# Masks written by ScalarE into PSUM under the scores, layer 0 sums by node over two tiles, and a first chunk of stage three ahead of its boundary

## The edit

Stage four: `lift`, `mark_absent` and the marker matmuls are gone. ScalarE writes `Relu(-STEEP * gl_sb)` into the PSUM pair of a group (`seed`), the score matmuls accumulate on it (q now has the opposite sign), and VectorE subtracts the pair from the table. Group 3's scores come after the matmul that spreads the maximum, and the ELU of a step comes before its last exponential. Stage two: the transposed weights of two tiles are kept whole (`qT` and `wsb1`), each 128 x 128 block of them is the stationary operand, the features are the moving one, and both tiles and the self features are accumulated in PSUM before one VectorE addition; so the sums stand by node, and stage three's turning (`turn_sums`) is gone. Stage three: the statistics of chunks 0 and 1 and the normalisation of chunk 0 are before the stage boundary, and q's projection has a PSUM pair of its own.

```diff
@@ stage four, VectorE @@
             def mask(t, v, g):
...
                 dve.wait_ge(s_ready, t * NSG + g + 1)
-                if g < LIFT:
-                    dve.wait_ge(lifted, t * LIFT + g + 1)
                 V.tensor_tensor(twos(v, a, n).rearrange("p k d i -> p k i d"),
+                                gl_sb[:, v, a * P:(a + n) * P].rearrange("p (k i d) -> p k i d", d=P, i=2),
                                 score_bank(g)[:, 0:n * P].rearrange("p (k i d) -> p k i d", d=P, i=2),
-                                gl_sb[:, v, a * P:(a + n) * P].rearrange("p (k i d) -> p k i d", d=P, i=2),
-                                ALU.add).then_inc(masked, 1)
-
-            def lift(t, v, turn, g):
-
-                part = gl_sb[:, v, SG[g][0] * P:(SG[g][0] + SG[g][1]) * P]
...
-                V.scalar_tensor_tensor(out=part, in0=part, scalar=STEEP, in1=part, op0=ALU.mult, op1=ALU.min).then_inc(lifted, 1)
+                                ALU.subtract).then_inc(masked, 1)
@@ stage four, ScalarE @@
-            def mark_absent(t, v, turn):
...
-                nc.scalar.activation(absent[:, v % 2, LIFTED:], gl_sb[:, v, LIFTED:NT * P], ACT.Relu, scale=-STEEP).then_inc(absent_ready, 1)
+            def seed(t, v, turn, g):
+
+                a, n = SG[g][0], min(SG[g][1], NT - SG[g][0])
                 act.wait_ge(gl[v], turn * 16 + 16)
+                act.wait_ge(masked, t * NSG + g + 1)
+                nc.scalar.activation(score_bank(g)[:, 0:n * P], gl_sb[:, v, a * P:(a + n) * P], ACT.Relu,
+                                     scale=-STEEP).then_inc(seeded, 1)
...
             def act_step(t, v, turn):
+                def next_seed(g):
+                    if live(t + 1):
+                        seed(t + 1, (v + 1) % RING, turn + (v + 1) // RING, g)
+
+                if live(t):
+                    seed(t, v, turn, 2)
+                    seed(t, v, turn, 3)
                 if live(t - 1):
                     w, s = (v - 1) % RING, t - 1
                     act.wait_ge(mb_ready, s + 1)
                     act.wait_ge(sub_done, s * NSG + NSG)
                     nc.scalar.copy(mbc[:, w % 2, :], ps(7)[:, 0:P]).then_inc(mbc_ready, 1)
-                    for g, (a, n) in enumerate(SG):
+                for g, (a, n) in enumerate(SG):
+                    if g == NSG - 1 and live(t - 3):
+                        elu(t - 3, (v - 3) % 2)
+                    if live(t - 1):
                         act.wait_ge(sub_done, 2 * NSG + s * NSG + g + 1)
                         part = sm[:, w, a * P:(a + n) * P]
                         nc.scalar.activation(part, part, ACT.Exp).then_inc(exp_done, 1)
...
+                    if g < 2:
+                        next_seed(g)
@@ stage four, TensorE @@
             def scores(t, v, g):
                 a, n = SG[g]
-                if g == LIFT:
-                    pe.wait_ge(absent_ready, t + 1)
-                pe.wait_ge(masked, t * NSG + g + 1)
-                for b, e in ((0, 4), (4, min(n, NT - a))):
-                    if g >= LIFT:
-                        T.matmul(score_bank(g)[:, b * P:e * P], minus_b[:], absent[:, v % 2, (a + b) * P:(a + e) * P],
-                                 start=True, stop=False, skip_group_check=True)
-                    for j in range(b, e):
-                        ins = T.matmul(score_bank(g)[:, j * P:(j + 1) * P], kT[:, (a + j) * P:(a + j + 1) * P],
-                                       qT[:, bass.ds(t * P, P)], start=g < LIFT, stop=True, skip_group_check=True)
+                pe.wait_ge(seeded, t * NSG + g + 1)
+                for j in range(min(n, NT - a)):
+                    ins = T.matmul(score_bank(g)[:, j * P:(j + 1) * P], kT[:, (a + j) * P:(a + j + 1) * P],
+                                   qT[:, bass.ds(t * P, P)], start=False, stop=True, skip_group_check=True)
                 ins.then_inc(s_ready, 1)
...
                 if now:
                     scores(t, v, 2)
-                    scores(t, v, 3)
                 if before:
...
                     T.matmul(ps(7)[:, 0:P], ones[:], diag[:], start=True, stop=True).then_inc(mb_ready, 1)
+                if now:
+                    scores(t, v, 3)
@@ stage two, TensorE and VectorE @@
+TURNS = (((0, 1), (2, 3), (4, 5), (6,)), ((0, 1), (2, 3), (4, 5), (6,)))
+SUMS = ((None, 0, 1, 2), (3, 4, 5, 6))
+ADDS = (((4, 5), (6, None)), ((0, 1), (2, 3)))
...
-            def pe_product(s, w, j):
...
-                T.matmul(ps(6 + at)[:, 0:n], hvb[:, w, :], wsb[:, at, 0:n], start=True, stop=True).then_inc(l0_mm, 1)
-
-            def turn_sums(d):
...
-                    ins = T.transpose(pair(0)[:, j * P:(j + 1) * P], kT[:, a:a + P], ident[:])
...
+            def pe_sum(q, j, parts, first=False):
...
+                pe.wait_ge(l0_add, NPC + 2 + NPC * q + max(j - 1, 0))
+                for s, w in parts:
+                    pe.wait_ge(l0_ev, 2 + NPC * s + j + 1)
+                for h in range(k):
+                    cols = slice((a + h) * P, (a + h + 1) * P)
+                    to = ps(6 + j % 2)[:, h * P:(h + 1) * P]
+                    if first:
+                        T.matmul(to, hT[:, cols], wts[:, WS_, :], start=True, stop=False, skip_group_check=True)
+                    for n, (s, w) in enumerate(parts):
+                        ins = T.matmul(to, wsb[w][:, cols], hv[:, bass.ds(s, 1), :].rearrange("p t f -> p (t f)"),
+                                       start=n == 0 and not first, stop=n == len(parts) - 1, skip_group_check=True)
+                ins.then_inc(l0_mm, 1)
...
-            def dve_piece(s, w, j):
...
-                V.tensor_tensor(kT[:, cols], kT[:, cols], ps(6 + at)[:, 0:n * P], ALU.add).then_inc(l0_add, 1)
+            def add_sum(q, j, first=False):
...
+                    V.tensor_tensor(flat, flat, part, ALU.add).then_inc(l0_add, 1)
@@ stage three @@
-            def dve_last_tile():
+            def dve_last_tile(q):
 
                 for j in range(NPC):
-                    dve_piece(NT - 1, 0, j)
-                    if j == 2:
+                    add_sum(q, j)
+                    if j == 3:
+                        dve.wait_ge(l0_add, NPC + 2 + NPC * q + 2)
                         statistics(0)
+                    if j == NPC - 2:
+                        inverse(0)
+                dve.wait_ge(l0_add, NPC + 2 + NPC * q + 3)
+                statistics(1)
...
-                if d + 2 < NC:
-                    turn_sums(d + 2)
                 pe.wait_ge(hc_ready, d + 1)
...
-                pe.wait_ge(proj_a, d * 2 + 1)
-                across(2, WQ_, q_mm)
+                across(0, WQ_, q_mm)
...
+            normalise_chunk(0)
             end_stage(pool, 2)
```

More of the change, by code:

```diff
@@ L468, in _, with normalise_chunk @@
                 start_slow(pool)
[L470 to L473, removed]
+            def normalise_chunk(d):
                 pool.wait_ge(ln_done, d + 1)
@@ L481, in _ @@
                 pool.tensor_tensor(xn[:, d % 2, :, :], xn[:, d % 2, :, :], shift, ALU.add).then_inc(xn_ready, 1)
+            normalise_chunk(0)
+            end_stage(pool, 2)
+            pool.memset(vals[:, :, D:D + 1], 1.0)
+            pool.memset(gl_sb[:, :, NT * P:NTP * P], -FLOOR).then_inc(pad_ready, 1)
+            for d in range(1, NC):
+                normalise_chunk(d)
             end_stage(pool, 3)
@@ L623, in act_tile @@
                         if isinstance(t, int) and t == 0 and j == 7:
-                            act_self(0, 4)
                             take_windows(3, 5)
[L626 to L633, removed]
+                        if p is not None and j % 2 == 1:
+                            for piece in TURNS[v][j // 2]:
+                                act_piece(t - 1, 1 - v, piece, p)
                 act_features(0, 3)
@@ L714, in act_step @@
                         nc.scalar.activation(part, part, ACT.Exp).then_inc(exp_done, 1)
[L715 to L726, removed]
+                    if g < 2:
+                        next_seed(g)
+            act.wait_ge(primed, 1)
+            seed(0, 0, 0, 0)
+            seed(0, 0, 0, 1)
             for t in range(LOOP_FROM):
@@ L855, in statistics @@
                 flat = xs[:, tiles(d), :].rearrange("p t f -> p (t f)")
-                dve.wait_ge(r_turned, d + 1)
-                V.scalar_tensor_tensor(out=flat, in0=pair(0)[:, 0:CW], scalar=0.0, in1=flat, op0=ALU.max,
+                V.scalar_tensor_tensor(out=flat, in0=kT[:, d * CW:(d + 1) * CW], scalar=0.0, in1=flat, op0=ALU.max,
                                        op1=ALU.add).then_inc(ln_step, 1)
@@ L902, in quad @@
                     V.tensor_tensor(block(0), along(F_KEY, KEYS), table(key_tab, KEYS), ALU.is_equal).then_inc(onehot, 1)
-                    for j in pieces:
-                        dve_piece(t - 2, v, j)
+                    early, late = ADDS[v][u] if p is not None else (None, None)
+                    if early is not None:
+                        add_sum(p, early, first)
```

(164 more changed lines are left out.)

118 lines of the change are left out of this document (48 added, 70 removed).

## What the kernel has to compute

```python
h = relu(layernorm(x))
# layer 0: weighted sum over the edges of every node
self_features = h @ W_S.T + b_S
neighbour     = h[dst] @ W_N.T + b_N
agg           = segment_sum(neighbour * exp(-edge_weight)[:, None], src)
x = x + relu(self_features + agg)
# layer 1: attention over the edges
h = relu(layernorm(x))
q, k, v = h @ Wq + bq, h @ Wk + bk, h @ Wv + bv
logits = sum(q[dst] * k[src], -1) / sqrt(128)
alpha  = softmax of logits over the edges of each dst
x = x + elu(segment_sum(alpha[:, None] * v[src], dst) + h @ Ws + bs)
```

## Where the time went without the edit

| | |
|---|---|
| median of three runs | 850.38 us (849.42 to 850.85) |
| profiled execution: its own time, its span | 843.88 us, 842.1 us |
| busy share of the span: TensorE, VectorE, ScalarE, GpSimd | 90%, 88%, 59%, 30% |
| mean granted TensorE clock | 0.988 |
| chain that ended last: TensorE, VectorE, ScalarE | 72%, 12%, 5% |

### One profiled run, no edit

One profiled execution on the slowest core, in us unless ns is written; L12 is line 12 of the kernel. 1 busy time (PEld: TensorE's weight loads), 2 busy tenths in 40 slices (PEclk: granted clock), 3 DMA queues, 4 the chain that ended last, 5 costly groups with the idle time before them and its releaser, 6 DMA issues.

```text
span 842.1 us, 22919 instructions
## 1 busy us (share of the span) xinstructions
PE 759.0 (90%) x8798; PEld 654.6 (78%) x8798; DVE 742.9 (88%) x914; ACT 494.8 (59%) x1013; POOL 255.0 (30%) x206
## 2 busy tenths in 40 slices
PE   0278999999999999999998688899999999999996
PEld 0166777777777777777775467899999999999996
DVE  6785999999999999999994548999999999999971
ACT  4879667677676776776774251535545544545534
POOL 4772000000000000000000320655665765765756
PEclk9999999999999999999999799999999999999999
DMA  9821223123132132131131612223343342342400
GB/s 261 264 78 80 81 92 144 78 107 126 78 126 107 78 138 95 78 156 78 78 156 79 249 66 79 79 81 100 146 162 94 149 162 93 150 162 92 152 7 11
DMA packets 17661, 96.63 MB, mean 115 GB/s; under 512 B 2610, under 2 KB 8860, under 8 KB 11100
## 3 DMA queue, kind: packets, MB, share of 16 engines
q1 hardware_dynamic: 14572, 90.02, 28.1%
q0 software_dynamic: 3056, 6.17, 2.9%
HBM read 51.55 MB, written 44.63 MB: 114 GB/s over the span
## 4 chain that ended last, share of the span: by engine, by line
PE 72%; DVE 12%; issue 10%; ACT 5%; DMA 1%; DVEq 1%; POOL 0%; POOLq 0%; ACTq 0%; PEldq 0%; PEld 0%
PE bank L1303 18%; PE bank L1292 16%; PE bank L1131 14%; PE bank L1121 6%; PE bank L1160 5%; DVE oh_key L908 5%; PE bank L1158 5%; DVE kT L845 3%; PE bank L1289 3%; PE bank L1255 2%; ACT kT L550 1%; PE bank L1260 1%; PE bank L1098 1%; DVE junk L755 1%; ACT qT L539 1%
## 5 line engine op out<-in xcount | busy, mean ns | idle before, releaser
L489 POOL TENSOR_TENSOR sm<-sm,mbc 128x768 f32<-128x768 f32 x100 | 174.3, 1776 | 98.0 <-ACT mbc L710 98.0
L1131 PE MATMUL bank<-wsb,hvb 128*128 128x512 f32 (+1 forms) x350 | 165.2, 577 | 13.7 <-DVE kT L845 12.5
L1158 PE MATMUL bank<-oh_key,oh_lo 128*128 128x100 bf16 x1600 | 170.5, 208 | 1.9 <-ACT wst L614 1.9
L1160 PE MATMUL bank<-oh_key,oh_lo 128*128 128x50 bf16 x3200 | 170.8, 187 | 0.0
L1160 PEld LDWEIGHTS bank<-oh_key,oh_lo 128*128 128x128 bf16 x3200 | 163.8, 97 | 1.1
L1292 PE MATMUL bank<-qT,kT 128*128 (+1 forms) x1250 | 161.4, 278 | 1.2 <-DVEq L180 1.2
L1158 PEld LDWEIGHTS bank<-oh_key,oh_lo 128*128 128x128 bf16 x1600 | 155.8, 97 | 7.7 <-issue 5.5
L1292 PEld LDWEIGHTS bank<-qT,kT 128*128 128x128 f32 x1250 | 157.6, 195 | 3.9 <-DVEq L180 1.3
L1303 PE MATMUL bank<-vals,sm 128*128 128x129 f32 x1250 | 155.0, 281 | 0.0
L1303 PEld LDWEIGHTS bank<-vals,sm 128*128 128x128 f32 x1250 | 151.0, 196 | 0.1
L596 ACT COPY wsb<-bank 128x512 f32<-128x512 f32 (+1 forms) x175 | 88.0, 553 | 106.5 <-PE bank L1121 106.5
(11 more groups left out here) (125 smaller groups left out, 740.8 us busy)
## 6 DMA issues: line engine op xcount, KB each, us to landing
gt<-gst SPq DMA_DIRECT2D x25, 1600.0 KB, 5.6
gl_sb<-gt SPq DMA_DIRECT2D x25, 1600.0 KB, 6.7
records<-rec SPq DMA_DIRECT2D x1, 2015.0 KB, 8.2
out<-res SPq DMA_DIRECT2D x24, 64.0 KB, 1.5
src_i<-in_src SPq DMA_DIRECT2D x1, 403.0 KB, 5.8
w_in<-in_edge_weight SPq DMA_DIRECT2D x1, 403.0 KB, 6.3
dst_i<-in_dst SPq DMA_DIRECT2D x1, 403.0 KB, 6.8
dstn_i<-in_dst_next SPq DMA_DIRECT2D x1, 403.0 KB, 7.1
```

Source lines behind the costliest of these rows:

```text
L489: pool.tensor_tensor(part, part, top, ALU.subtract).then_inc(sub_done, 1)
L1131: T.matmul(ps(6 + at)[:, 0:n], hvb[:, w, :], wsb[:, at, 0:n], start=True, stop=True).then_inc(l0_mm, 1)
L1158: T.matmul(cells, lo, oh_key[:, u, m, 0:2 * KEYS, i], start=True, stop=False, skip_group_check=True)
L1160: ins = T.matmul(cells[:, KEYS:2 * KEYS], lo, oh_key[:, u, m, (1 + w) * KEYS:(2 + w) * KEYS, i], start=False, stop=w == 2, skip_group_chec ...
```

## Measured

Faster: a run takes 3.1% less time than it did.

The kernel after takes 824.96 us (median of four runs, 822.52 to 826.23), the kernel before 850.62 us beside it. The ratio is 0.9693 with a 95% interval of 0.967 to 0.9716: 25.7 us less, 24.2 to 28.1 by the interval. The forecast was 818 us with a range of 802 to 836.

The account below looks back on a forecast made before the run. TensorE was taken to bound stages two and four, latency stage three. Minus 21 (stage four), minus 5 (two) and minus 8 (three) sum to minus 34; with a little held back for stage two's tail, 818 us, range 802 to 836.

Parts of the forecast that it names:

- 25 us off for the markers: Stage four: the marker matmuls leave TensorE's stream, 31.8 us in the profile, counted as 25 of some 34 us.
- the loop through the seeds: Stage four: seed, scores, maximum, subtraction, exponential and next seed come close to the new step; 4 us given back.
- minus 21 us: Stage four's total: 25 us off for the marker matmuls, 4 us given back for the loop through the seeds.
- stops being a second limit: Stage four: VectorE, busy 276.4 of 305 us, loses its lifts, 81.1 us, and no longer limits beside TensorE.
- the case that each step exposes a mask and a seed: Stage four: scores wait about 2 us a step, TensorE stalls 50 us, time about 862 us; chance of slower 0.06.
- minus 5 us: Stage two: products cost TensorE about the same; half of VectorE's additions go, with most of TensorE's 9.6 us wait.
- minus 8 us forecast: Stage three, called latency: no turning, an early first chunk and q's own pair together take 8 us off.

## Review

### Why the prediction was right, and where it was wrong

**The main cause: stage four lost 0.88 us a step, 22 us in all, because TensorE's marker matmuls and a wait of TensorE for a mask of VectorE left the step together.** With the new stage four alone on the old stages one to three the kernel took 830.32 us against 852.57, 22.2 us less, and the step fell from 12.69 to 11.81 us, as in the full change. The prediction took 25 us off for the markers, gave 4 us back for the loop through the seeds, and so had minus 21 us. The size was right, in part by luck. Putting four marker matmuls of zeros a step back into the kernel after brought the step to 12.50 us and the time to 840.5 us: the markers are worth 0.69 us a step, 17 us, not the 1 us that 25 us over 25 steps come to. Nothing had to be given back. The other 0.19 us, nearly 5 us in all, were TensorE's wait for a mask (3.5 us in 20 steps before, none after), and no term of the prediction had them.

**Taking out the markers alone gave only a third of it, since part of their time lay beside that wait.** Taking the markers out of the kernel before and leaving the lifts gave 845.6 us, 7.0 us less, with a step of 12.41 us. In the kernel before, VectorE makes the mask of group 1 after it has taken up the maximum that TensorE transposes; in the kernel after, the masks of groups 0 and 1 both come ahead of it. VectorE's timeline before and after:

```profile
648.18 0.29 DVE L1014 TENSOR_REDUCE mcol<-bank 128x1 f32<-128x128 f32 x1 [0.49 <-PE bank L1313]
...
648.80 0.96 DVE L991 TENSOR_TENSOR sm<-bank,gl_sb 128x768 f32<-128x768 f32 x1
```

```profile
647.57 1.81 DVE L994 TENSOR_TENSOR sm<-gl_sb,bank 128x768 f32<-128x768 f32 x2
651.45 0.29 DVE L1010 TENSOR_REDUCE mcol<-bank 128x1 f32<-128x128 f32 x1 [2.07 <-PE bank L1280]
```

From the transpose over this mask to group 3's part of TensorE's program is 1.95 us, both before (647.87 to 649.82) and with the markers taken out (652.55 to 654.50). Two of the four markers lie within it, so without these two TensorE mostly waits longer, 8.2 us in 20 steps instead of 3.5. With the path gone and the zeros in the markers' place the kernel took 840.5 us, 4.5 us less than with the old stage four on the same new stages one to three (845.02). So 7.0 and 4.5 us alone are 22.2 together. The prediction said that VectorE without its 81 us of lifts "stops being a second limit", and put no time on it. What waited was a path through both engines, with VectorE idle 0.49 us just before the mask. The lifts left and the mask moved into the place of one of them in the same edit; no run moves the mask with the lifts kept, so how much of the gain needed the lifts gone is not shown.

**The seeds behind the exponentials cost nothing in the steady step.** The prediction gave 4 us back for a loop of seed, scores, maximum, subtraction, exponential and next seed, and named 862 us for the case that each step exposes a mask and a seed. After, TensorE waits for no seed between 540 and 790 us, and is busy for all 250. A seed takes 824 ns, an exponential 901 ns, and ScalarE had the room: 182 us of 285.

**Stage two: the sign fits, the gain was larger, and the limiting engine was another.** The prediction held TensorE for the bound, with VectorE close behind, and gave minus 5 us. The windows of stage two before and after, 300 to 400 us:

```profile
300.00:400.00 100.00, 96.93 (x1492) 76.00 (x1489) 99.45 (x110) 70.05 (x154) 0.00 (x0) 1.00 0.25 102
```

```profile
300.00:400.00 100.00, 98.41 (x1737) 97.60 (x1736) 88.93 (x87) 70.23 (x150) 0.00 (x0) 1.00 0.24 98
```

VectorE was busy 99.45 us of 100 before, TensorE 96.93; after it is TensorE with 98.41. From 100 to 440 us the profile lists no wait of VectorE before and 41 us of waits for TensorE after. The products cost TensorE about the same, as the prediction said: 144.6 us before and 142.5 after in that window. From the first to the last one-hot matmul the time fell from 395.5 to 385.7 us, and the tail behind it grew from 15.5 to 18.8 us. That is 6.5 us less, or about 9 against the two traces of the old stage two that have the gap in stage one. The new stages one to three with the old stage four took 7.5 us off, and the traces place all of that in stage two.

**The step that failed: stage three, minus 8 us forecast, plus 0.5 us measured.** The prediction's three reasons were the turning that is gone, the early first chunk and q's own PSUM pair. Together they came to nothing. TensorE's timeline of one chunk, before and after, shows why the turning and q's own PSUM pair gave none:

```profile
481.09 0.71 PE L1266 MATMUL bank<-ident,xn 128*128 128x128 f32 x5
481.64 0.71 PE L1138 MATMUL bank<-ident,kT 128*128 128x128 f32 x5
482.60 1.35 PE L1255 MATMUL bank<-hc,wts 128*128 128x512 f32 x4 [0.25 <-ACT hc L691]
...
487.19 0.71 PE L1266 MATMUL bank<-ident,xn 128*128 128x128 f32 x5
```

```profile
481.96 0.71 PE L1236 MATMUL bank<-ident,xn 128*128 128x128 f32 x5
483.46 1.35 PE L1225 MATMUL bank<-hc,wts 128*128 128x512 f32 x4 [0.79 <-ACT hc L676]
...
488.06 0.71 PE L1236 MATMUL bank<-ident,xn 128*128 128x128 f32 x5
```

The turning of the sums (`ident,kT`, 0.55 us) stood in the time in which TensorE waits for ScalarE's relu anyway; without it TensorE waits 0.79 us instead of 0.25. A chunk takes 6.10 us before (481.09 to 487.19) and after (481.96 to 488.06). The next chunk before took 6.73 us (487.19 to 493.92), since ScalarE made a marker in it; that is gone, but the identity matmuls that prime the PSUM pairs for the seeds take 1.06 us behind the last chunk after. q's projection had not waited either. The early chunk moved work ahead of a boundary that then waits for that work: TensorE idles 5.83 us there instead of 3.69 and 1.98, and the first turning is only 1.0 us earlier (472.74 against 473.77). Then the first chunk takes it back: from its first projection to the next turning is 7.03 us after and 5.14 before, at a lower granted clock. With the early chunk undone the kernel took 824.4 us, the same within its interval; the traces alone give the early chunk 1.8 us (43.8 against 42.0 from the last product to the first scores).

Why 825 us rather than 818 (the terms summed to minus 34, or 816): stage three's 8.5 us, against which stand 2 to 4 us more in stage two and 1 us more in stage four than forecast. The two halves run alone took off 22.2 and 7.5 us, 29.7 in all; the whole change took off 25.7 (24.2 to 28.1). The medians of the kernel before were 850.62, 852.57 and 851.84 us in the three sets of runs, so part of these 4 us is scatter between the sets; the rest stays open.

### What to carry to other kernels

Before counting a removed instruction as a gain, follow what its engine waits for next, through the other engine's program: here 0.69 us of removed matmuls gave 0.28 us a step as long as a path of 1.95 us over the other engine stayed. In stage three a removed instruction that stood in the shadow of a wait was worth nothing, and work moved ahead of a barrier was worth little, since the barrier then waited for it. Compare the profiled execution's own time with the timed ones first: here a trace 6.5 us below its median lacked a gap that the others had.

### What the runs showed of the hardware

A lift of 128x768 took 0.95 us in one place of the step and 2.75 in another. Timelines of VectorE and GpSimd before:

```profile
644.94 2.75 DVE L1001 SCALAR_TENSOR_TENSOR gl_sb<-gl_sb 128x768 f32<-128x768 f32 x1
...
650.97 0.95 DVE L1001 SCALAR_TENSOR_TENSOR gl_sb<-gl_sb 128x768 f32<-128x768 f32 x1
```

```profile
641.52 5.36 POOL L489 TENSOR_TENSOR sm<-sm,mbc 128x768 f32<-128x768 f32 x3
```

The slow one starts while GpSimd subtracts, and the 1.80 us that it loses is about one subtraction (1777 ns). A mask, with one operand in PSUM, takes 0.95 us at 644.07 us beside the same subtractions. The Trainium skill, page "SBUF — State Buffer", section "Who interferes with whom", says that a VectorE instruction with two SBUF inputs contends with a GpSimd instruction that reads SBUF; the trace agrees, with 1.80 us. So the mean of 1844 ns that the profile before gives for a lift was a mixture, and without the lifts stage four has neither this contention nor the work.

TensorE's granted clock went to half, the 1.2 GHz level (0.50 from 470 to 474 us in both traces, and to 478 in the one of after), following idle time of 3.69 us before and 5.83 us after at the boundary of stages two and three. Windows of the kernel before and after:

```profile
478.00:482.00 4.00, 4.00 (x32) 3.52 (x31) 2.10 (x8) 1.82 (x4) 0.00 (x0) 1.00 1.03 438
```

```profile
478.00:482.00 4.00, 4.00 (x23) 3.26 (x22) 0.83 (x1) 1.22 (x3) 0.00 (x0) 0.73 1.01 432
```

After, the low clock lasts past 478 us, and a projection of 1.35 us takes 2.50 us; the second chunk's turning then comes at 481.96 us, 0.9 us later than before, although the first had come 1.0 us earlier.
